# A decoder layer in float32: probability transposition behind the scores, remainders behind the reciprocal

## The diff under test

On TensorE the first half of the previous tile's transposition is put behind the first half of the scores; on ScalarE its copy is put behind the norm of x1, and on VectorE its remainder behind the shift of the first half. The remainders of A0 and A2 move from ahead of the second remainder of the probabilities to a new place behind the reciprocal. In the first iteration T1 and T0 come ahead of A1 and A3, ST, SB and SW come earlier, Q0 and Q1 take their usual places, and GpSimd makes the state ahead of its norms. In the tail the fourth transposition of the expert layer moves one slot later, and the second product waits for it instead of the first.

```diff
--- before.py
+++ after.py
@@ -210,18 +210,17 @@
         "B0": ((0, 7), (0, 8), (1, 0)), "B1": ((0, 7), (0, 8), (1, 0)),
         "B2": ((1, 1), (1, 1), (1, 3)), "B3": ((1, 1), (1, 1), (1, 3)),
         "T1": ((1, 5), (1, 8), (1, 10)), "T0": ((1, 7), (1, 9), (2, 0)),
-        "A0": ((2, 2), (2, 3), (2, 5)), "A2": ((2, 2), (2, 3), (2, 5)),
+        "A0": ((2, 2), (2, 3), (2, 6)), "A2": ((2, 2), (2, 3), (2, 6)),
         "A1": ((2, 7), (2, 8), (2, 10)), "A3": ((2, 7), (2, 8), (2, 10)),
         "ST": ((3, 1), (3, 1), (3, 3)),
         "SB": ((3, 7), (3, 8), (3, 10)), "SW": ((3, 7), (3, 8), (3, 10)),
         "Q0": ((3, 8), (4, 0), (4, 0)), "Q1": ((3, 8), (4, 1), (4, 2))}
     FIRST_ORDER = {
         "A0": ((0, 7), (0, 8), (0, 10)), "A2": ((0, 7), (0, 8), (0, 10)),
-        "A1": ((1, 5), (1, 8), (1, 10)), "A3": ((1, 5), (1, 8), (1, 10)),
-        "T1": ((2, 4), (2, 6), (2, 8)), "T0": ((2, 4), (2, 6), (2, 9)),
-        "ST": ((3, 3), (3, 3), (3, 8)),
-        "SB": ((4, 1), (4, 1), (4, 3)), "SW": ((4, 1), (4, 1), (4, 3)),
-        "Q0": ((4, 2), (4, 3), (4, 5)), "Q1": ((4, 2), (4, 5), (4, 5))}
+        "T1": ((1, 4), (1, 6), (1, 8)), "T0": ((1, 4), (1, 6), (1, 9)),
+        "A1": ((2, 4), (2, 8), (2, 10)), "A3": ((2, 4), (2, 8), (2, 10)),
+        "ST": ((3, 1), (3, 1), (3, 2)),
+        "SB": ((3, 5), (3, 8), (3, 10)), "SW": ((3, 5), (3, 8), (3, 10))}
     TOGETHER = {"A0": "A2", "A1": "A3", "B0": "B1", "B2": "B3"}
     ENGINES = ("pe", "act", "dve")
 
@@ -245,10 +244,9 @@
 
         if it != -1:
             return NAMES
-        keys = [n for n in NAMES if n[0] == "A"]
-        rest = [n for n in NAMES if n[0] != "A"]
+        early, rest = ("A0", "A2"), [n for n in NAMES if n not in ("A0", "A2")]
         i = rest.index("T1")
-        return rest[:i] + keys + rest[i:]
+        return [*rest[:i], *early, *rest[i:]]
 
     def number(it, name, kinds=NAMES):
 
@@ -551,10 +549,10 @@
         has_sim, has_z, has_prev, has_xT, has_x1T = parts(it, slot)
         n = 4 * it + slot
         prep = lambda place: [pe_prep(pe, x, j, par(it - j)) for x, j in at("pe", slot, place, it)]
+        if has_sim:
+            pe_sim(pe, it, slot, 0)
         if has_prev:
             pe_pT(pe, n - 1, (slot - 1) % 2, 0)
-        if has_sim:
-            pe_sim(pe, it, slot, 0)
         prep(1)
         if has_sim:
             pe_sim(pe, it, slot, 1)
@@ -573,6 +571,8 @@
             need(pe, "tr_taken", 4 * NB + 1)
             ff["pe_transposes"](pe, 0, 1)
             ff["pe_transposes"](pe, 0, 2)
+        if (it, slot) == (NB - 1, 2):
+            ff["pe_transposes"](pe, 0, 3)
         if tail_tile(it, slot) is not None:
             ff["pe_up"](pe, 0, tail_tile(it, slot))
         if has_z and it != -1:
@@ -585,8 +585,6 @@
         if (it, slot) == (NB - 1, 0):
             need(pe, "z_taken", NTILES)
             ff["pe_transposes"](pe, 0, 0)
-        if (it, slot) == (NB - 1, 1):
-            ff["pe_transposes"](pe, 0, 3)
         if tail_tile(it, slot) is not None:
             ff["pe_up"](pe, 0, tail_tile(it, slot) + 1)
         if has_prev:
@@ -666,12 +664,12 @@
         q = slot % 2
         prep = lambda place: [act_prep(act, x, j) for x, j in at("act", slot, place, it)]
         prep(0)
-        if has_prev:
-            act_pT(act, n - 1, 0)
         if has_x1T:
             need(act, "nmr1", n + 4)
             need(act, "o_taken", n - 4)
             act_norm(act, 1, 1 - q, h1[:, 1 - q, :], x1[:, par(1 if slot else 0), (slot - 1) % 4, 1:C + 1], "x1_ready")
+        if has_prev:
+            act_pT(act, n - 1, 0)
         prep(1)
         if has_sim:
             act_exp(act, n, q, 0)
@@ -696,11 +694,13 @@
         if (it, slot) == (NB - 1, 1):
             ff["act_transposes"](act, 0, 1)
             ff["act_transposes"](act, 0, 2)
+        if (it, slot) == (NB - 1, 2):
+            ff["act_transposes"](act, 0, 3)
         if tail_tile(it, slot) is not None:
             ff["act_up"](act, 0, tail_tile(it, slot))
         prep(8)
-        if (it, slot) in ((NB - 1, 0), (NB - 1, 1)):
-            ff["act_transposes"](act, 0, 3 * slot)
+        if (it, slot) == (NB - 1, 0):
+            ff["act_transposes"](act, 0, 0)
         if tail_tile(it, slot) is not None:
             ff["act_up"](act, 0, tail_tile(it, slot) + 1)
         if (it, slot) == (NB - 2, 3):
@@ -790,13 +790,13 @@
             dve.wait_ge(s["o_taken"], n - 1)
             dve_stats(dve, 2, n - 2, q, h2[:, q, :])
         prep(1)
-        if has_prev:
-            dve_pT(dve, n - 1, 0)
         if has_sim:
             dve_max(dve, n, 0)
         prep(2)
         if has_sim:
             dve_shift(dve, n, q, 0)
+        if has_prev:
+            dve_pT(dve, n - 1, 0)
         prep(3)
         if has_sim:
             dve_max(dve, n, 1)
@@ -814,6 +814,7 @@
             dve.wait_ge(s["sum_made"], n + 1)
             need(dve, "p_ready", 2 * n - 2)
             dve.reciprocal(rz[:, q, :], zsum[:, :]).then_inc(s["rz_made"], 1)
+        prep(6)
         if has_z:
             need(dve, "z_made", n + 5)
             dve_stats(dve, 0, n + 4, q, zb[:, :].rearrange("p (a c) -> p a c", c=P)[:, 0:4:3, :])
@@ -826,13 +827,15 @@
         if (it, slot) == (NB - 1, 1):
             ff["dve_transposes"](dve, 0, 1)
             ff["dve_transposes"](dve, 0, 2)
+        if (it, slot) == (NB - 1, 2):
+            ff["dve_transposes"](dve, 0, 3)
         if tail_tile(it, slot) is not None:
             ff["dve_up"](dve, 0, tail_tile(it, slot))
         prep(10)
         if (it, slot) == (NB - 1, 0):
             ff["dve_free"](dve)
-        if (it, slot) in ((NB - 1, 0), (NB - 1, 1)):
-            ff["dve_transposes"](dve, 0, 3 * slot)
+        if (it, slot) == (NB - 1, 0):
+            ff["dve_transposes"](dve, 0, 0)
         if tail_tile(it, slot) is not None:
             ff["dve_up"](dve, 0, tail_tile(it, slot) + 1)
         if (it, slot) == (NB - 1, 3):
@@ -945,13 +948,14 @@
         q = slot % 2
         if tile_exists(n - 2):
             pool_rstd_twice(pool, n - 2, q)
+        if (it, slot) == (-1, 3):
+            pool_state(pool, it)
         if it == -1:
             pool_rstd(pool, 0, n + 4, q)
         if it == -1:
             pool_rstd(pool, 1, n + 4, q)
             pool_xb(pool, n + 5, it + 1 if slot < 3 else it + 2, (slot + 1) % 4, par(1 if slot < 3 else 2))
         if (it, slot) == (-1, 3):
-            pool_state(pool, it)
             for j in range(1, 4):
                 pool_x1_bias(pool, n - 3 + j, j, par)
         if has_x1T and it != -1:
@@ -1676,6 +1680,8 @@
 
         if j == 0:
             pe.wait_ge(s["w_lo_made"], 2 * E * g + 1)
+            pe.wait_ge(s["xt_taken"], 4 * g + 3)
+        if j == 1:
             pe.wait_ge(s["xt_taken"], 4 * g + 4)
         pe.wait_ge(s["up_free"], 2 * FC * E * g + j + (3 if j >= 2 else 1))
         pe_tile(pe, g * E, 0, j, 0, 0)
```

## What the kernel has to compute

```python
x = _layernorm(x + _L0_attn_ref(...))   # linear attention: a product of two 16x16 states per head
x = _layernorm(x + _L0_xattn_ref(...))  # 16 heads of 64, 64 context tokens per batch
x = _layernorm(x + _L0_ffn_ref(...))    # 8 experts, 256 -> 1024 -> 256
# cross attention
q = x @ Wq.T
k, v = jnp.split(context @ Wkv.T, 2, axis=-1)
sim = jnp.einsum('bhid,bhjd->bhij', q, k) * SCALE
attn = jax.nn.softmax(sim, axis=-1)
out = jnp.einsum('bhij,bhjd->bhid', attn, v)
return out.transpose(...).reshape(...) @ Wout.T + b_out
```

## Where the time went without the edit

| what | before |
|---|---|
| time, median of 3 runs | 1244.94 us (1244.93 to 1247.97) |
| profiled execution: time, span | 1244.77 us, 1242.9 us |
| busy share of the span: PE, DVE, ACT, POOL | 97%, 69%, 45%, 47% |
| 310 to 372 us (steady): PE, DVE, ACT busy; granted clock | 61.69, 54.15, 35.38 of 62 us; 1.00 |
| 62 to 124 us (first iteration): PE busy; granted clock | 46.02 of 62 us; 0.89 |
| 806 to 868 us (last attention slots): PE busy; granted clock | 53.83 of 62 us; 0.94 |
| 814 to 818 us: granted clock | 0.76 |
| PE waits, once each: for t_sb of DVE, for sbdT of POOL | 3.7 us, 4.8 us |
| mean of one: score matmul pass starts after the one before; pT_hi on ACT; shift on DVE; pT_lo on DVE | 0.23 us; 595 ns; 690 ns; 678 ns |

### Its profile

The page is one execution under the profiler, slowest core; times in us unless marked ns, Lnnn a source line. Parts: engine busy times, 40 slices in busy tenths (PEclk is TensorE's granted clock), DMA queues, the critical chain, the costliest instruction groups (busy, mean ns, idle before and its releaser), DMA issues.

```text
span 1242.9 us, 27255 instructions
## 1 busy us (share of the span) xinstructions
PE 1201.6 (97%) x10512; PEld 1050.0 (84%) x10512; DVE 863.6 (69%) x1694; ACT 555.1 (45%) x1097; POOL 584.7 (47%) x968
## 2 busy tenths in 40 slices
PE   8986999999999999999999999989999999999998
PEld 7865888888888888888888888877799899899888
DVE  5555988989889889889888898988523423432435
ACT  2123556555555555565565555545523412421420
POOL 2233665666666566656666576655322112202201
PEclk9997999999999999999999999999999999999999
DMA  9821012011111111120110111310222011021001
GB/s 274 225 63 35 20 51 61 19 60 44 35 52 53 34 54 44 35 60 20 60 50 30 59 46 35 125 39 26 95 69 69 1 69 69 1 69 69 1 1 35
DMA packets 88740, 70.07 MB, mean 56 GB/s; under 512 B 41379, under 2 KB 82084, under 8 KB 88613
## 3 DMA queue, kind: packets, MB, share of 16 engines
q1 hardware_dynamic: 86580, 67.67, 17.9%
q10 hardware_dynamic: 2032, 0.66, 0.2%
HBM read 42.09 MB, written 26.22 MB: 55 GB/s over the span
## 4 chain that ended last, share of the span: by engine, by line
PE 70%; POOL 8%; issue 8%; DVE 6%; ACT 1%; POOLq 0%; DVEq 0%
PE sim L137 6%; PE sim L138 6%; PE sim L139 6%; PE ob L137 5%; PE ob L139 5%; PE ob L138 5%; PE pt L499 4%; PE pw L393 3%; PE pt L139 2%; PE pt L138 2%; PE pt L137 2%; PE pw L456 2%; PE pw L137 2%; POOL prob L965 2%; PE pw L139 2%
## 5 line engine op out<-in xcount | busy, mean ns | idle before, releaser
L1616 POOL TENSOR_TENSOR w_lo<-w_raw,w_hi 128x2048 fp32r<-128x2048 f32 x16 | 73.7, 4610 | 221.0 <-ACT w_hi L1556 167.8
L137 PE MATMUL ob<-b_hi,pT_hi 128*128 128x256 f32 x512 | 151.5, 296 | 0.0
L138 PE MATMUL ob<-b_lo,pT_hi 128*128 128x256 f32 x512 | 144.1, 281 | 0.0
L139 PE MATMUL ob<-b_hi,pT_lo 128*128 128x256 f32 x512 | 144.1, 281 | 0.0
L965 POOL TENSOR_TENSOR prob<-prob,rz 128x512 f32<-128x512 f32 x128 | 130.9, 1043 | 12.4 <-DVE rz L816 12.4
L732 ACT ACTIVATE pT_hi<-pt 128x512 fp32r<-128x512 f32 x128 | 76.1, 595 | 112.0 <-PE pt L499 111.3
L726 ACT ACTIVATE prob<-prob 128x512 f32<-128x512 f32 x128 | 81.1, 633 | 95.5 <-DVE prob L870 95.4
L137 PEld LDWEIGHTS ob<-b_hi,pT_hi 128*128 128x128 f32 x512 | 97.4, 190 | 8.3 <-issue 5.4
L138 PEld LDWEIGHTS ob<-b_lo,pT_hi 128*128 128x128 f32 x512 | 97.6, 191 | 1.8
L139 PEld LDWEIGHTS ob<-b_hi,pT_lo 128*128 128x128 f32 x512 | 96.9, 189 | 0.0
L635 ACT ACTIVATE x<-h,nmr,rstd 128x256 f32<-128x256 f32 x128 | 76.5, 598 | 41.6 <-POOL nmr L891 24.4
(11 more groups left out here) (244 smaller groups left out, 3720.4 us busy)
## 6 DMA issues: line engine op xcount, KB each, us to landing
xraw<-in_x SPq DMA_DIRECT2D x16, 512.0 KB, 4.0
kv_scratch<-stage SPq DMA_DIRECT2D x32, 256.0 KB, 3.5
x_scratch<-x SPq DMA_DIRECT2D x64, 128.0 KB, 1.7
out_x<-o_sb SPq DMA_DIRECT2D x64, 128.0 KB, 1.7
w_raw<-in_L_ffn_experts_inter SPq DMA_DIRECT2D x8, 1024.0 KB, 5.1
w_raw<-in_L_ffn_experts_out SPq DMA_DIRECT2D x8, 1024.0 KB, 7.8
kraw<-kv_scratch SPq DMA_DIRECT2D x16, 256.0 KB, 2.9
vraw<-kv_scratch SPq DMA_DIRECT2D x16, 256.0 KB, 2.8
```

Source lines behind the costliest of these rows:

```text
L137: pe.matmul(out, lh, rh, start=first, stop=False)
L138: pe.matmul(out, lh, rl, start=False, stop=False)
L139: return pe.matmul(out, ll, rh, start=False, stop=last)
```

## Timing with the edit

Slower: a run takes 4.7% more time than it did.

| what | before | after |
|---|---|---|
| time, median of 4 runs each | 1245.58 us | 1303.89 us (1302.83 to 1305.27) |
| ratio, 95% interval | | 1.0468 (1.0451 to 1.0484) |
| span of the profiled execution | 1242.9 us | 1301.1 us |
| from one G to the next, mean of 12 batches | (745.25 - 162.74) / 12 = 48.54 us | (800.95 - 160.11) / 12 = 53.40 us |
| start of G in slot 0 of batch 0 | 116.01 us | 109.86 us |

The change cost 58 us. G is the group of 16 matmuls that stands once per iteration in slot 0, right behind the second transposition of the probabilities, so its starts mark the batches. The first iteration gained 6.15 us in this execution; 12 x 4.86 = 58.3 us were lost between the first marked G (slot 0 of batch 1) and the last (batch 13), 3.5 us between slot 0 of batch 0 and the first marked G, and 2.5 us behind the last.

What follows compares the result with a forecast made beforehand. TensorE was taken to bound the steady batches: 14 x 2.0 + 15 x 1.9 = 56 us of waits, -6 in the first iteration, -5 in the tail, sum +45, so 1290 us, range 1266 to 1314; slower 0.88.

Steps and rivals of the forecast that it cites:

- TensorE sets the time in the steady batches: Steady batches: TensorE, busy 61.69 of 62 us at full granted clock, sets the time; any wait is added to the end.
- In slot 0 the second transposition waits about 2.0 us: Slot 0: about 5.2 us pass against 3.2 of TensorE work, a new wait of about 2.0 us, 14 times.
- In slot 2 A1 and A3 wait 1.9 us for the moved remainders: Slot 2: A0 and A2 remainders start at about 386.2, take 1.29 us; TensorE waits about 1.9 us, 15 times.
- Slot 3 inherits a late VectorE: Slot 3: VectorE about 0.3 us later, about cancelled by the present wait for probabilities; nothing added to the sum.
- The granted clock could fall behind the new waits: After the new waits: granted clock, 0.76 after one such wait in the tail, could fall too; no size given.
- The first iteration saves 6 us, the tail 5: First iteration: waits of 3.7 and 4.8 us shrink, less a new one, -6; tail: scores cover part of probability waits, -5.

## Afterwards

### Why the prediction was right, and which steps were off

The kernel became 58 us slower (1303.89 us against 1245.58), where about 45 us were forecast, and the main cause is the transposition put behind the scores. With the first half of the transposition back ahead of the scores and the remainders of A0 and A2 back at their old place the kernel took 1239.77 us; with only the transposition left behind the scores 1276.43, so that move alone costs 36.7 us; with only the A remainders left behind the reciprocal 1264.89, so that one costs 25.1 us. Together they cost 64.1 us, a little more than the sum of 61.8.

- *TensorE sets the time in the steady batches, so a wait of it is added to the end.* It held: three waits of 1.95, 1.45 and 0.61 us, less one of 0.29 that went, make 3.72 us, and a batch without a fall of the clock became 3.72 to 3.77 us longer (52.26 to 52.31 against 48.54).
- *In slot 0 the second transposition waits about 2.0 us, because Q1's conversion now stands behind the late copy and its remainder ahead of the shift.* It held: 1.95 us, 14 times, with the chain in the order that was said. With Q1 moved out of that chain the wait was 0.36 us and the kernel took 1271.31 us.
- *In slot 2 A1 and A3 wait 1.9 us for the moved remainders, and the reciprocal cannot come earlier.* The wait came, but it was over-sized and the reason given for the reciprocal was wrong: 1.45 us, 15 times, 21.6 us in all against 28.5. The reciprocal did come earlier: 4.66 us behind the start of A0's matmuls (402.99 - 398.33) against 4.87 before (385.95 - 381.08). It stood at 4.66 in the three kernels with the remainders behind it and at 4.87 in the three with the remainders ahead of the last pT_lo, so the remainders had held it, and not the exponentials. Besides, the remainders took 1.22 us and not 1.29, began 0.17 us behind the reciprocal's start, and TensorE asked for the banks 0.07 us later (402.98 - 398.33 against 385.66 - 381.08).
- *Slot 3 inherits a late VectorE, 0.3 us, which cancels against its present wait.* Wrong in size and cause: 0.61 us, 14 times, so 4.5 us more than assumed once the 0.29 is taken off. With the A remainders put back it stayed at 0.62 us; with the transposition put back it was gone. So it comes from the first half of the transposition: its remainder on VectorE (pT_lo) starts only when the shift and ScalarE's copy, now behind the norm of x1, are both done (411.01 and 411.06, start 411.09); the two were not separated.
- *The granted clock could fall behind the new waits.* It did, but the sum had no term for it. Behind the wait of slot 0 TensorE comes to G, the 16 matmuls that mark a batch; they ran at a lowered clock (0.61 in one of them) in 8 of 13 batches, and a batch with such a fall was 1.72 us longer: 14 us, the largest single miss of the sum.
- *The first iteration saves 6 us, the tail 5.* The first iteration saved 6.15 us in the profiled execution of the changed kernel, where the granted clock was 0.95 between 76 and 110 us. That it met the 6 is luck: in the four other kernels with the same first iteration it was 0.79 to 0.85 there, against 0.84 before, and they saved 0.9 to 3.6 us. From the last G to the end the changed kernel took 2.5 us more, but 1.45 + 0.61 + 1.94 + 1.28 - 0.28 = 5.0 us of the new waits fall there, so the tail gained about 2.5 us, half of what was assumed. The waits for probabilities there did go, from 0.89 + 2.28 + 0.50 + 2.59 = 6.3 us to 0.5, but 0.97 + 1.51 + 1.61 + 0.93 + 0.36 = 5.4 us of waits for the remainder of the first half came in: the cover was paid for by the loop that costs time in the steady batches. The clock is in the tail's gain too. It fell behind the wait of slot 0 in batch 14, and the kernel before had two falls in its tail (0.57 from 812 to 816 us, 0.64 from 854 to 858).

```profile
853.00:857.00 4.00, 4.00 (x20) 0.57 0.22 70
```

This is the windows view of the changed kernel behind the wait in batch 14.

The sum of the terms as measured: 27.3 (slot 0) + 21.6 (slot 2) + 4.5 (slot 3) + 13.8 (clock) - 6.2 (first iteration) - 2.5 (tail) = 58.5 us, against 58.2 us between the two spans. The sum that was forecast was 45 us; the clock makes up all of that gap, and the other misses (slot 2 about 7 us too dear; slot 3 4.5 and the tail 2.5 us too cheap) cancel among themselves by luck.

### What to carry to other kernels

When an engine that sets the time runs in program order and two of its instructions share one buffer, count the loop from the first to the second through the other engines, link by link, with what each engine's program order puts in between, and compare it with the work the first engine has in the meantime. A move that covers one wait (here 0.29 us per batch for probabilities) can make such a loop the longer side: moving the first of the two back by 1.4 us used up the slack (with nothing else in the loop a wait of 0.36 us was left), and a conversion of something unrelated in the loop added 1.6 us. Price a new wait of some 2 us on TensorE with a chance of a slow stretch of the clock behind it, 1.6 to 1.7 us each here (52.32 against 50.75 us per batch with the A remainders put back, 53.98 against 52.26 in the changed kernel).

### What the runs showed of the hardware

The granted clock fell behind waits of 1.95 us, though not each time: behind 9 of 14 such waits in the changed kernel and 4 of 14 with the A remainders put back. Behind the 14 waits of 1.45 us that were left with the transposition put back it was 1.00 each time. The length of the wait does not settle it: in the tail of the kernel before the clock fell behind a wait of 2.28 us and stayed at 1.00 behind one of 2.59 us. What tells a wait that brings a fall from one that does not was not settled. The Trainium skill, page "TensorE: Matmul & The Clock Gate", section "What's actually happening", calls the number of slow matmuls at a kernel's start variable from run to run; no run here compares starts, but the first iteration, 76 us in, varies likewise. All five kernels with the new order of the first iteration issue the same work on TensorE up to slot 0 of batch 0, with the same 2.66 us wait ahead of T1, and between 76 and 110 us the granted clock was 0.95 in the profiled execution of the changed kernel and 0.85 in that with the A remainders back.

```profile
76.00:110.00 34.00, 23.95 (x294) 0.95 0.15 48
```

```profile
76.00:110.00 34.00, 24.34 (x283) 0.85 0.15 48
```

The first fence is the windows view of the changed kernel, the second that of the one with the A remainders back. G of batch 0 started at 109.86 us in the first and at 112.46 us in the second. With Q1 taken out of the chain it was 0.85 and 112.73 us, with the transposition put back 0.82 and 114.00, with both put back 0.79 and 115.07: the lower the granted clock, the later G. The kernel before had 0.84 and 116.01 us, so at a like clock (0.84 to 0.85) the new order saved 3.3 to 3.6 us of the first iteration; by this estimate the rest of the 6.15 us is the clock of that one execution.
